# Attention outputs computed turned, with the values as weights; probabilities divided before they are turned; expert orders reworked

## The edit

The scores' keys are stored by half blocks, so that both blocks of 64 queries of a unit see their 128 keys in the same order of rows, and the probabilities of a block of 128 queries can be turned together. ScalarE divides the probabilities before they are turned. The output product has the values as weights (64 tokens on rows 0 to 63 or 64 to 127 of the array, 128 columns) and the turned probabilities as moving data, so that the output comes out turned; step X on TensorE, the shifted copy of the values and its DMA go. One O step covers the second rows of one head and the first rows of the other. The matmuls that cleared the accumulators of the down product go, as its first product starts the accumulation. All engines' lists are written anew; for the experts, Y0 comes behind FM14, FL14 and FM15 and its second half is a step of its own (YA), and ScalarE's DH stands before HI. The diff, cut to its core (of the lists only the expert part):

```diff
     FL5.8 FM6.8 FL6.8 FM7.8 FL7.8 FM8.8 FL8.8 FM9.8 FL9.8 FM10.8 FL10.8 FM11.8 FL11.8 FM12.8 FL12.8 FM13.8 FL13.8
-    Y0.8 FM14.8 FL14.8 FM15.8 FL15.8 FM16.8 FL16.8 FM17.8 FL17.8 FM18.8 FL18.8 FM19.8 FL19.8 FM20.8 FL20.8 FM21.8 FL21.8
+    FM14.8 FL14.8 FM15.8 Y0.8 FL15.8 YA0.8 FM16.8 FL16.8 FM17.8 FL17.8 FM18.8 FL18.8 FM19.8 FL19.8 FM20.8 FL20.8 FM21.8
...
-    GK0.8 GX1.8 HI2.8 DH3.8 SI3.8 UH5.8 SI4.8 GI1.8 UH6.8 HI3.8 DH4.8 HI4.8 SI5.8 GK1.8 UH7.8 HI5.8 DH5.8
+    GK0.8 GX1.8 HI2.8 DH3.8 SI3.8 UH5.8 DH4.8 GI1.8 HI3.8 SI4.8 UH6.8 HI4.8 SI5.8 GK1.8 UH7.8 DH5.8 HI5.8
...
-        k_t = sb("k_t", [128, 2, 2, WIN + T])
+        k_t = sb("k_t", [128, 2, 2, WIN + T + WIN])
         v_sb = sb("v_sb", [128, 2, NB, 2 * DH])
-        v_off = sb("v_off", [128, 2, NB, 2 * DH])
...
-        wm_sb = v_off[:, :, :, :].rearrange("p s b d -> p (s b d)")[:, 0:KD * 6 * D].rearrange(
+        wm_sb = rot[:, :, :, :].rearrange("p s b d -> p (s b d)")[:, 0:KD * 6 * D].rearrange(
...
-        T_BANK, O_BANK, X_BANK = bank[2], bank[3], bank[4]
-        W_BANK = (bank[5], bank[4])
+        T_BANK, O_BANK, W_BANK = bank[2], bank[3:5], bank[5]
...
+        def key_halves(slot, part, rows=slice(0, 128)):
+
+            return k_t[rows, slot, part, :].rearrange("p (u n) -> p u n", u=2)
+
+        def seen_keys(rows, slot, part, b, c):
+
+
+            if c:
+                return key_halves(slot, part, rows)[:, :, 64 * b:64 * b + 64]
+            return k_t[rows, slot, part, 0:T].rearrange("p (u n) -> p u n", u=2)[
+                :, :, 64 * b:64 * b + 64]
+
         def place(t, slot):
 
             part, cols = t // 2 % 2, (t % 2) * 512
             if t < 4:
-                return q_t[:, slot, part, cols:cols + 512]
-            return k_t[:, slot, part, WIN + cols:WIN + cols + 512]
+                return q_t[:, slot, part, cols:cols + 512].rearrange("p (b u i) -> p u b i", b=4, u=2)
+            return key_halves(slot, part)[:, :, cols // 2:cols // 2 + 256].rearrange(
+                "p u (b i) -> p u b i", b=4)
...
-            def move_values(slot):
-                sp.dma_start(v_off[0:64, slot, 1:NB], v_sb[64:128, slot, 0:NB - 1]) \
-                    .then_inc(v_moved[slot], 16)
-                sp.dma_start(v_off[64:128, slot, :], v_sb[0:64, slot, :]).then_inc(v_moved[slot], 16)
...
-                    pool.tensor_tensor(out=place(first, slot), in0=rot[:, n % 2, 0],
-                                       in1=rot[:, n % 2, 3], op=ALU.subtract).then_inc(rotated, 1)
-                    pool.tensor_tensor(out=place(first + 2, slot), in0=rot[:, n % 2, 2],
-                                       in1=rot[:, n % 2, 1], op=ALU.add).then_inc(rotated, 1)
+                    pool.tensor_tensor(out=place(first, slot), in0=by_half_block(rot[:, n % 2, 0]),
+                                       in1=by_half_block(rot[:, n % 2, 3]),
+                                       op=ALU.subtract).then_inc(rotated, 1)
+                    pool.tensor_tensor(out=place(first + 2, slot),
+                                       in0=by_half_block(rot[:, n % 2, 2]),
+                                       in1=by_half_block(rot[:, n % 2, 1]),
+                                       op=ALU.add).then_inc(rotated, 1)
...
                 if kind == "T":
                     act.wait_ge(p_turned, unit + 1)
                     if unit >= 2:
-                        act.wait_ge(o_ready, unit - 1)
+                        act.wait_ge(o_ready, 4 * p + n // 2 * 2)
                     act.activation(probs_t[:, n % 2], T_BANK[:, :], ACT.Copy).then_inc(p_kept, 1)
                 if kind == "O":
-                    act.wait_ge(o_ready, unit + 1)
                     act.wait_ge(summed, unit + 1)
+                    for b in range(4):
+                        view = probs[:, n % 2, b * 128:b * 128 + 128]
+                        last = act.activation(view, view, ACT.Identity,
+                                              scale=row_inv[:, n % 2, b:b + 1])
+                    last.then_inc(divided, 1)
+                if kind == "X":
+                    act.wait_ge(o_ready, 4 * p + n // 2 * 2 + 2)
                     if unit >= 2:
-                        act.wait_ge(o_turned, unit - 1)
-                    for b in range(4):
-                        last = act.activation(o_norm[:, n % 2, b * 128:b * 128 + 128],
-                                              O_BANK[:, b * 128:b * 128 + 128], ACT.Identity,
-                                              scale=row_inv[:, n % 2, b:b + 1])
-                    last.then_inc(o_kept, 1)
-                if kind == "X":
-                    act.wait_ge(o_turned, unit + 1)
-                    act.activation(o_hi[:, n % 2], X_BANK[:, :], ACT.Copy).then_inc(oh_kept, 1)
+                        act.wait_ge(w_ready, 4 * p + n // 2 * 2)
+                    act.activation(o_hi[:, n % 2], O_BANK[n % 2][:, :], ACT.Copy).then_inc(oh_kept, 1)
...
                 if kind == "XL":
                     dve.wait_ge(oh_kept, unit + 1)
-                    dve.tensor_tensor(out=o_lo[:, n % 2], in0=X_BANK[:, :],
+                    dve.tensor_tensor(out=o_lo[:, n % 2], in0=O_BANK[n % 2][:, :],
...
+                if kind == "YA":
...
-            def clear():
-
-                for j in range(2):
-                    pe.matmul(bank[j][:, :], zero_bf, mask_sb[:, 0], start=True,
-                              stop=False, skip_group_check=True)
...
-                    pe.wait_ge(zeroed, 3)
                     pe.wait_ge(lg_done, 1)
                     pe.wait_ge(masked, 4 * PAIRS)
-                    clear()
                 if n == CH:
                     pe.wait_ge(y_scaled, 2)
-                    clear()
                 for b in range(4):
                     dst = bank[b // 2][:, (b % 2) * 256:(b % 2) * 256 + 256]
                     for a, w in ((0, 0), (0, 1), (1, 0)):
                         last = pe.matmul(dst, act_parts[a][:, n % 2, b * 128:b * 128 + 128],
-                                         wo_parts[w][:, 0, n % 2], start=False, stop=True,
+                                         wo_parts[w][:, 0, n % 2],
+                                         start=n % CH == a == w == b % 2 == 0, stop=True,
                                          skip_group_check=True)
...
-                                        k_t[rows, slot, part, q0:q0 + 128],
+                                        seen_keys(rows, slot, part, 4 * n + b, c),
                                         start=part == 0, stop=part == 1)
...
                 if kind == "T":
-                    pe.wait_ge(exped, unit + 1)
+                    pe.wait_ge(divided, unit + 1)
                     if unit >= 1:
                         pe.wait_ge(p_kept, unit)
                     for b in range(4):
                                             probs[:, head, b * 128:b * 128 + 128], id_sb[:, :])
                     last.then_inc(p_turned, 1)
                 if kind == "O":
-                    if n == 0:
-                        pe.wait_ge(v_moved[slot], 32 * (p // 2) + 32)
-                    pe.wait_ge(p_kept, unit + 1)
-                    if unit >= 1:
-                        pe.wait_ge(o_kept, unit)
-                    for b in range(4):
-                        for c, source in enumerate((v_off, v_sb)):
-                            q0 = b * 128 + 64 * c
-                            last = pe.matmul(
-                                O_BANK[64 * c:64 * c + 64, b * 128:b * 128 + 128],
-                                probs_t[:, head, q0:q0 + 64],
-                                source[:, slot, group * 4 + b, head * 128:head * 128 + 128],
-                                start=True, stop=True)
-                    last.then_inc(o_ready, 1)
-                if kind == "X":
-                    pe.wait_ge(o_kept, unit + 1)
-                    if unit >= 1:
-                        pe.wait_ge(ol_kept, unit)
-                    if head == 0 and unit >= 2:
-                        pe.wait_ge(w_added, unit)
-                    for b in range(4):
-                        last = pe.transpose(X_BANK[:, b * 128:b * 128 + 128],
-                                            o_norm[:, head, b * 128:b * 128 + 128], id_sb[:, :])
-                    last.then_inc(o_turned, 1)
+                    if head == 0:
+                        pe.wait_ge(p_kept, unit + 2)
+                        for v in (n, n + 1):
+                            of = fill("V", v, p)
+                            pe.wait_ge(of[1], of[3])
+                        if unit:
+                            pe.wait_ge(ol_kept, unit)
+                    else:
+                        pe.wait_ge(o_first, unit + 1)
+
+                    def first_rows(h, b):
+
+                        cols = slice(b * 128, b * 128 + 128)
+                        return pe.matmul(O_BANK[h][:, cols],
+                                         v_sb[0:64, slot, 4 * group + b, h * 128:h * 128 + 128],
```

(100 more changed lines are left out.)

57 lines of the change are left out of this document (22 added, 35 removed).

## The computation

```python
scores = jnp.einsum('bhqd,bhkd->bhqk', Q, K) / math.sqrt(DH)
attn = jax.nn.softmax(scores + mask[None, None], axis=-1)   # j <= i and j >= i - 63
out = jnp.einsum('bhqk,bhkd->bhqd', attn, V)
out = out.transpose(0, 2, 1, 3).reshape(b, l, H * DH)
out = _lora_proj(out, wo, oA, oB, lora_scale)
...
h = jnp.einsum('th,ehi->eti', x, w1)
g = jnp.einsum('th,ehi->eti', x, w3)
y_all = jnp.einsum('eti,eih->eth', jax.nn.silu(h) * g, w2)
```

## Where the time went without the edit

| What | Before |
|---|---|
| Time, median of 3 runs (lowest to highest) | 482.82 us (481.38 to 483.19) |
| Profiled execution: its time, its span | 483.53 us, 481.7 us |
| TensorE matmuls busy | 440.1 us, 91% |
| VectorE busy | 298.7 us, 62% |
| ScalarE busy | 255.6 us, 53% |
| GpSimd busy | 228.0 us, 47% |
| Share of TensorE in the chain that ended last | 83% |

### One profiled run, no edit

How to read it: one execution, slowest core, us unless ns; L and a number is a source line. 1 busy time by engine, 2 the same in 40 slices (tenths; PEclk the granted TensorE clock), 3 DMA queues, 4 the chain that set the end, 5 groups by cost and what they waited for, 6 DMA issues and landing times.

```text
span 481.7 us, 10019 instructions
## 1 busy us (share of the span) xinstructions
PE 440.1 (91%) x3806; PEld 385.2 (80%) x3806; DVE 298.7 (62%) x540; ACT 255.6 (53%) x691; POOL 228.0 (47%) x178
## 2 busy tenths in 40 slices
...
GB/s 244 351 83 95 83 34 159 68 1 171 35 1 53 152 101 50 54 3 88 105 2 83 56 23 84 50 50 24 44 77 88 28 115 112 43 114 95 96 56 44
DMA packets 17183, 38.77 MB, mean 80 GB/s; under 512 B 2352, under 2 KB 8624, under 8 KB 16624
## 3 DMA queue, kind: packets, MB, share of 16 engines
...
q10 hardware_dynamic: 256, 0.39, 0.3%
...
## 4 chain that ended last, share of the span: by engine, by line
PE 83%; DVE 8%; issue 2%; ACT 2%; DMA 2%; POOL 1%; SPq 0%; POOLq 0%; DVEq 0%; ACTq 0%
PE bank L1017 53%; PE bank L1169 7%; PE bank L1210 7%; PE bank L1186 6%; PE bank L1223 3%; PE bank L1198 2%; DMA lora_raw<-in_lora_pairs 2%; PE bank L1036 1%; PE bank L1150 1%; DVE q_t L766 1%; PE bank L1261 1%; DVE rot L736 1%; DVE rot L732 1%; DVE v_sb L997 1%; DVE res L750 1%
## 5 line engine op out<-in xcount | busy, mean ns | idle before, releaser
L1017 PE MATMUL bank<-hi_t,w_hi 128*128 128x512 f32 x240 | 99.6, 415 | 12.2 <-POOL w_lo L483 5.0
L1017 PE MATMUL bank<-lo_t,w_hi 128*128 128x512 f32 x240 | 96.3, 401 | 0.0
L1017 PE MATMUL bank<-hi_t,w_lo 128*128 128x512 f32 x240 | 96.2, 401 | 0.0
L483 POOL TENSOR_TENSOR w_lo<-w_raw,w_hi 128x640 fp32r<-128x640 f32 x28 | 44.0, 1571 | 74.4 <-ACT w_hi L646 74.4
L1017 PEld LDWEIGHTS bank<-hi_t,w_hi 128*128 128x128 f32 x240 | 46.5, 194 | 22.3 <-issue 9.1
L1017 PEld LDWEIGHTS bank<-hi_t,w_lo 128*128 128x128 f32 x240 | 46.4, 194 | 11.0
L1017 PEld LDWEIGHTS bank<-lo_t,w_hi 128*128 128x128 f32 x240 | 46.7, 195 | 7.5
L589 ACT ACTIVATE probs<-probs,neg_max 128x128 f32<-128x128 f32 x128 | 49.7, 401 | 2.9 <-DVE neg_max L929 2.9
L605 ACT ACTIVATE o_norm<-bank,row_inv 128x128 f32<-128x128 f32 x128 | 36.3, 368 | 26.4 <-PE bank L1210 26.4
L423 POOL TENSOR_TENSOR w_lo<-w_raw,w_hi 128x512 fp32r<-128x512 f32 x24 | 31.4, 1317 | 30.1 <-ACT w_hi L526 29.8
L449 POOL TENSOR_TENSOR q_t<-rot 128x512 f32<-128x512 f32 x16 | 20.7, 1291 | 51.2 <-issue 32.2
...
## 6 DMA issues: line engine op xcount, KB each, us to landing
...
```

The costliest lines, as they stand in the source:

```text
L483: pool.tensor_tensor(out=w_lo[:, 0, n % 2, 0:UPW], in0=raw_up(n), in1=w_hi[:, 0, n % 2, 0:UPW].bitcast(f32), op=ALU.subtract).then_inc(up_ ...
L1017: last = pe.matmul(dst, lhs(a, at), rhs(b, at), start=n == 1, stop=n == 3 * len(contraction), **more)
```

## Timing with the edit

Change in run time: -4.6%.

The changed kernel takes 460.68 us (median of 10 runs, 459.19 to 461.33), the kernel before 482.75 us on the same chip: a ratio of 0.9537 with a 95% interval of 0.9514 to 0.956, or 22.1 us less. The profiled execution has a span of 458.8 us against 481.7 us.

The account below looks back on a forecast made before the run. It took TensorE to bound the kernel where the change acts. From 482.8 us, less 14.1 (turning), 1 (clearing) and 4 (experts), plus 3 (output step) and 1 (probabilities), it summed to 467.7 and predicted 467.5 us, range 461 to 475.

Parts of the forecast that it names:

- TensorE bounds the attention: From 25 to 265 us TensorE is busy 235.15 of 240 us, so work taken off it there leaves the time.
- the second turning: Turning of the attention's outputs on TensorE, removed by the change: 0.44 us a unit, 14.1 us saved over 32 units.
- the attention's part of the sum: Attention terms together: 14.1 us saved by removed turnings, less 3 us for output products and 1 us for the probabilities' path.
- Output step on row tiles: Attention's output product, 18 records on two row tiles instead of 16: 0.1 us more a unit, 3 us in all.
- The way to the other side: Output product's 128-column weights load one after the other: 1.98 us instead of 1.02, 496 us; slower by over 0.5%: 0.08.
- Experts, priced at 4 us: At the switch of token halves, moving the output step behind VectorE's ungated product saves wait and lost clock, 4 us.
- the lost clock: TensorE's clock of 0.83 from 410 to 430 us: some regained, within 4 us that included 3 us of wait.
- Clearing matmuls: Four matmuls clearing the down product's accumulators, busy 1.4 us, are removed: 1 us saved.
- The longer way of the probabilities: In the attention, one more step before the probabilities' turning may cost 1 us at the ends.

## Afterwards

### Why the prediction was right in direction and too small

**Main cause.** More than half of the gain of 22.1 us comes from two places in the experts' lists and not from the attention: the low and high parts of chunk 8's up weights are now made ahead of the rounding of chunk 7's product, and VectorE does the output step of the first half of the tokens behind the next chunks' products. With these two places alone mended in the kernel before, it took 469.77 us, 13.1 us less; with them alone put back in the changed kernel, it took 472.59 us, 11.9 us more. The rest, 9.1 or 10.3 us by the one or the other way, comes from all else that was changed, the attention above all, where 8.9 us show directly: the first up product of the experts starts at 319.34 us and not at 328.20.

**That TensorE bounds the attention: right.** TensorE was busy 98% of the stage from 25 to 265 us before and after. With each turning of the probabilities done twice the changed kernel took 472.64 us, 12.0 us more, near the 14.1 us (32 units of 0.44 us) by which the second turning was priced. That the attention's part of the sum, 14.1 - 3 - 1 = 10.1 us, came near what it gave is partly luck: the output steps cost 4.4 us more than priced, and the waits at its end fell by 2.3 us where 1 us of cost was allowed.

**Output step on row tiles, priced at 3 us: too low.** It takes 1.25 us a unit where it took 1.02, which over 32 units is 7.4 us. Starts of pairs are 0.11 us apart in both kernels, so the ninth pair of records that a unit now has is about half of the 0.23 us. The other half lies with the half pairs at both ends, as the trace suggests; no run separated it. The way to the other side, weights that load one after the other, didn't come: that would have been 18 records of 0.11 us, 1.98 us.

**Experts, priced at 4 us: this is the step that failed.** The forecast took up the wait of 4.5 us for VectorE's ungated product (of a chunk without an expert gate) and put all of the experts' gain on the switch between the two halves of the tokens, where VectorE's output step stood ahead of that product. That place is worth 5.0 us by the median with the output step alone put back (465.67 us; its runs lie 2.3 to 6.4 us over the changed kernel) and 6.6 us in the trace, so its size was about right. But the first releaser in the row from which this wait was read, TensorE's high-part product with 12.2 us of idle time, was GpSimd's low part of the weights, 5.0 us in a single wait, and the sum had no term for it. It came from ScalarE's list: the high part of chunk 8's weights stood behind the rounding of chunk 7, which needs chunk 7's product, so the up products of two neighbouring chunks could not follow one another. The new list puts it ahead, and the trace gains 8.0 us there: 5.0 of wait, 2.75 of a product at the lower clock, and 0.2 of the matmul that lays out the expert gates behind it. The runs give 6.9 us, as the difference of 472.59 us with both places put back and 465.67 us with the output step alone.

**The clock.** In the profile before, the twelve up matmuls behind either wait took 5.49 and 5.46 us, and 2.75 us elsewhere. The granted clock was 0.50 in both stretches, the lower of TensorE's two levels, 1.2 and not 2.4 GHz, after it had stood for 5.0 and 3.25 us. The Trainium skill, page "TensorE: Matmul & The Clock Gate", Part 1, says that the gate passes half of the clock's pulses after TensorE was idle; the trace agrees, with a factor of about 2. With the slower matmuls behind it, the wait of 5.0 us cost 8.0 us here and that of 3.25 us 6.0 us, and the 1 us that the forecast had for the lost clock (4 us, of which 3 were wait) was too low for the profiled execution.

**Clearing matmuls, priced at 1 us: about right.** Two of the four took 0.58 us at the switch, and 0.38 us at the same place in the kernel before with the two places alone mended.

**The longer way of the probabilities, 1 us of cost at the ends: it didn't come.** TensorE's waits at the attention's end fell from 6.3 to 4.0 us, and the last 15 us of the kernel are 0.4 us shorter.

The sum with what was measured: 8.9 us attention (14.1 of turning and 2.3 us of shorter waits at its end, less 7.4 us of output steps, make 9.0), 8.0 us at chunk 8, 6.6 us at the switch (its clearing included), 0.4 us in the tail, less 0.9 us between the start of the experts and chunk 8, where the changed kernel's first down product runs at the lower clock: 23.0 of 22.9 us in span.
